# A recommender tower on one core: gathered rows and ids in two tiles by the chunk's parity, the gathers spread over all 16 units, the dense part padded to 128 rows

## The edit

Rows and ids of a chunk lie in one tile with two halves, `emb[:, c % 2]` and `ids_sb[:, c % 2]`; before, chunk 1 had a tile of its own and all others shared one. The gathers of chunk c + 2 begin behind the join of unit 8 of chunk c, and those of chunk c + 1 end behind that of unit 7, with `F * p // 16` as bounds: 2 or 3 fields a unit. Before, they began behind unit 10 with 3 a unit and ended behind unit 6. For chunk 1, whose first 24 fields are still gathered ahead of the first unit, the other 15 are spread over units 0 to 7 in place of 0 to 4. The ids of chunk c + 2 are loaded at the start of chunk c. `wt1_dense` and `dense_T` get 128 rows in place of 16, set to zero by VectorE at the start.

```diff
@@ -80,8 +80,6 @@
     TOP1_AT, TOP2_AT, TOP3_AT = (50, 51, 53, 54), (61, 63), 70
 
     DIAG_AT = ((22, 25, 28, 31), (75, 76, 77, 79), (101, 102, 104, 105), (142, 144, 147, 149))
-    GATHERS_FROM = 10
-    PER_UNIT = 3
     BEFORE_FIRST = 24
     FIELDS_A_SPLIT = 3
     SPLITS = 1 + F // FIELDS_A_SPLIT
@@ -109,7 +107,7 @@
         w2_low = sb("w2_low", [P, F, M], fp32r)
         w3 = sb("w3", [P, F, M])
         wt1 = sb("wt1", [P, 3, H1])
-        wt1_dense = sb("wt1_dense", [DC, H1])
+        wt1_dense = sb("wt1_dense", [P, H1])
         wt2 = sb("wt2", [P, M1, H2])
         wt3 = sb("wt3", [P, M2])
         bt1 = sb("bt1", [P, M1])
@@ -118,12 +116,10 @@
         own_sample = sb("own_sample", [P, J])
         own_shift = sb("own_shift", [R1, KK])
         keep = sb("keep", [R1, KK])
-        ids_sb = sb("ids_sb", [P, F], mybir.dt.int32)
-        ids_1 = sb("ids_1", [P, F], mybir.dt.int32)
-        emb = sb("emb", [P, F, D])
-        emb_1 = sb("emb_1", [P, F, D])
+        ids_sb = sb("ids_sb", [P, 2, F], mybir.dt.int32)
+        emb = sb("emb", [P, 2, F, D])
         emb_df = sb("emb_df", [P, D, F])
-        dense_T = sb("dense_T", [DC, B])
+        dense_T = sb("dense_T", [P, B])
         pair_a = sb("pair_a", [R1, N])
         pair_b = sb("pair_b", [R1, T1, N])
         prod = sb("prod", [R1, 2, N])
@@ -160,13 +156,12 @@
         filter3_in = sem("filter3_in")
         top_in = sem("top_in")
         dense_in = sem("dense_in")
-        ids_in = sem("ids_in")
-        ids_1_in = sem("ids_1_in")
-        gathered = sem("gathered")
-        gathered_1 = sem("gathered_1")
+        ids_in = [sem(f"ids_in_{i}") for i in range(2)]
+        gathered = [sem(f"gathered_{i}") for i in range(2)]
         ident_ready = sem("ident_ready")
         setup_done = sem("setup_done")
         ones_set = sem("ones_set")
+        zeros_set = sem("zeros_set")
         x0_stored = [[sem(f"x0_stored_{g}_{copy}") for copy in range(2)] for g in range(GRP)]
         pair_a_in = sem("pair_a_in")
         pair_b_in = [sem(f"pair_b_in_{i}") for i in range(len(PARTS))]
@@ -224,16 +219,9 @@
             if end:
                 end()
 
-        def rows_of(c):
-
-            return (emb_1, ids_1) if c == 1 else (emb, ids_sb)
-
         def wait_gathered(eng, c):
 
-            if c == 1:
-                eng.wait_ge(gathered_1, 16 * F)
-            else:
-                eng.wait_ge(gathered, 16 * F if c == 0 else 16 * F * c)
+            eng.wait_ge(gathered[c % 2], 16 * F * (c // 2 + 1))
 
         def has_second_next(c):
             return c + 2 < CHUNKS
@@ -242,8 +230,8 @@
 
         @block.sync
         def _(sp):
-            sp.dma_start(ids_sb[:], ids[0:P, :]).then_inc(ids_in, 16)
-            sp.dma_start(ids_1[:], ids[P:2 * P, :]).then_inc(ids_1_in, 16)
+            for c in range(2):
+                sp.dma_start(ids_sb[:, c, :], ids[c * P:(c + 1) * P, :]).then_inc(ids_in[c], 16)
             sp.dma_start(f0_fg[:, 0:F, :], f0.rearrange("(f g) m -> f g m", g=F)).then_inc(filter1_copied, 16)
             sp.dma_start(f0_fg[:, F:2 * F, :], f0.rearrange("(f g) m -> f g m", g=F)).then_inc(filter1_copied, 16)
             sp.dma_start(f0_gf[:, 0:F, :], f0.rearrange("(f g) m -> g f m", g=F)).then_inc(filter1_copied, 16)
@@ -259,7 +247,8 @@
             sp.dma_start(w3[:], AP(tensor=f2.tensor, offset=0,
                                    ap=[[M, P], [M * M, F], [1, M]])).then_inc(filter3_in, 16)
             sp.dma_start(wt1[:], W_top1[0:3 * P, :].rearrange("(k p) n -> p k n", p=P)).then_inc(top_in, 16)
-            sp.dma_start(wt1_dense[:], W_top1[3 * P:3 * P + DC, :]).then_inc(top_in, 16)
+            sp.wait_ge(zeros_set, 1)
+            sp.dma_start(wt1_dense[0:DC, :], W_top1[3 * P:3 * P + DC, :]).then_inc(top_in, 16)
             sp.dma_start(wt2[:], W_top2.rearrange("(k p) n -> p k n", p=P)).then_inc(top_in, 16)
             sp.dma_start(wt3[:], W_top3.rearrange("(k p) n -> p (k n)", p=P),
                          allow_slow_non_contiguous=True).then_inc(top_in, 16)
@@ -270,9 +259,8 @@
 
             def load_ids(c):
 
-                wait_gathered(sp, 0 if c == 2 else c - 1)
-                sp.dma_start(ids_sb[:], AP(tensor=ids.tensor, offset=P * F * c,
-                                           ap=[[F, P], [1, F]])).then_inc(ids_in, 16)
+                wait_gathered(sp, c - 2)
+                sp.dma_start(ids_sb[:, c % 2, :], ids[c * P:(c + 1) * P, :]).then_inc(ids_in[c % 2], 16)
 
             def first_group(c, g):
                 return c == 0 and g == 0
@@ -318,7 +306,7 @@
                 for copy in range(2):
                     sp.dma_start(AP(tensor=x0_twice.tensor, offset=base + copy * (F * N),
                                     ap=[[D, P // GRP], [N, F], [1, D]]),
-                                 rows_of(c)[0][P // GRP * g:P // GRP * (g + 1), :, :]).then_inc(x0_stored[g][copy], 16)
+                                 emb[P // GRP * g:P // GRP * (g + 1), c % 2, :, :]).then_inc(x0_stored[g][copy], 16)
 
             def load_x0R(c, h):
 
@@ -358,8 +346,8 @@
                         wait_gathered(sp, c + 1)
                         for of in range(GRP):
                             store_x0(c + 1, of)
-                        if has_second_next(c):
-                            load_ids(c + 2)
+                    if g == 0 and has_second_next(c):
+                        load_ids(c + 2)
                     if g == 0 and not (c == 0):
                         load_x0R(c, 1)
                     two_on = after(*after(c, g))
@@ -381,24 +369,19 @@
 
             def gather_waits(c):
 
-                if c == 1:
-                    pool.wait_ge(ids_1_in, 16)
-                elif c == 0:
-                    pool.wait_ge(ids_in, 16)
-                else:
-                    pool.wait_ge(ids_in, 16 * c)
+                pool.wait_ge(ids_in[c % 2], 16 * (c // 2 + 1))
+                if c >= 2:
 
                     for g in range(GRP):
                         for copy in range(2):
-                            pool.wait_ge(x0_stored[g][copy], 16 * c)
-                    pool.wait_ge(emb_copied, c)
+                            pool.wait_ge(x0_stored[g][copy], 16 * (c - 1))
+                    pool.wait_ge(emb_copied, c - 1)
 
             def gather(c, fields):
-                rows, index = rows_of(c)
                 for f in fields:
-                    pool.indirect_dma_start(rows[:, f, :], None, tables[f],
-                                            bass.IndirectOffsetOnAxis(ap=index[:, f:f + 1], axis=0)
-                                            ).then_inc(gathered_1 if c == 1 else gathered, 16)
+                    pool.indirect_dma_start(emb[:, c % 2, f, :], None, tables[f],
+                                            bass.IndirectOffsetOnAxis(ap=ids_sb[:, c % 2, f:f + 1], axis=0)
+                                            ).then_inc(gathered[c % 2], 16)
 
             def join(c, g, u):
 
@@ -417,9 +400,6 @@
                 pool.tensor_tensor(blocks[:, 1], blocks[:, 1], blocks[:, 0], ALU.add).then_inc(joined, 1)
                 pool.wait_ge(joined, JOINS * n + 3)
                 pool.tensor_tensor(blocks[:, 1, 0:2], blocks[:, 1, 0:2], blocks[:, 1, 2:4], ALU.add).then_inc(joined, 1)
-                if UG * g + u == GATHERS_FROM and has_second_next(c):
-
-                    gather_waits(c + 2)
                 pool.wait_ge(joined, JOINS * n + 4)
 
                 wait(pool, cross_summed, UG * (group(c, g) - 1))
@@ -435,20 +415,24 @@
             def body(c):
                 for i in range(U):
                     join(c, i // UG, i % UG)
-                    if i >= GATHERS_FROM:
-                        of, done, there = c + 2, PER_UNIT * (i - GATHERS_FROM), has_second_next(c)
+                    if i >= U // 2:
+                        of, part = c + 2, i - U // 2
                     else:
-                        of = c + 1
-                        first = c == 0
-                        done = PER_UNIT * i + (BEFORE_FIRST if first else PER_UNIT * (U - GATHERS_FROM))
-                        there = c < LASTC
-                    if there:
-                        gather(of, range(min(done, F), min(done + PER_UNIT, F)))
+                        of, part = c + 1, i + U // 2
+                    if of < CHUNKS:
+                        if part == 0:
+                            gather_waits(of)
+                        done = [F * p // U for p in (part, part + 1)]
+                        if of == 1:
+                            done = [BEFORE_FIRST + (F - BEFORE_FIRST) * p // (U // 2) for p in (i, i + 1)]
+                        gather(of, range(*done))
 
             chunks(pool, body, None)
 
         @block.vector
         def _(dve):
+            dve.memset(wt1_dense[:], 0.0).then_inc(zeros_set, 1)
+            dve.memset(dense_T[:], 0.0).then_inc(zeros_set, 1)
             dve.memset(x0R[:, :, F:FB], 1.0).then_inc(ones_set, 1)
 
             dve.wait_ge(ident_ready, 2)
@@ -574,7 +558,7 @@
```

(5 more changed lines are left out.)

## The computation

```python
x0 = e                                   # (1024, 39, 16): table_f[ids[:, f]]
xk = x0
for W in (f0, f1, f2):                   # each to 128 features
    z = einsum('bfd,bgd->bfgd', x0, xk).reshape(b, f * g, d)
    xk = einsum('bpd,pm->bmd', z, W)
    outs.append(xk)
z = sum(concatenate(outs, axis=1), axis=-1)          # (1024, 384)
h = maximum(concatenate([z, dense_ctx], 1) @ W_top1 + b_top1, 0)
h = maximum(h @ W_top2 + b_top2, 0)
y = h @ W_top3
```

## Where the time went without the edit

| what | value |
|---|---|
| time, median of 3 runs | 1362.09 us |
| profiled execution, its own time | 1357.34 us |
| its span | 1355.5 us |
| TensorE busy | 1268.2 us (94%) |
| VectorE busy | 1186.0 us (87%) |
| ScalarE busy | 860.9 us (64%) |
| GpSimd busy | 1051.4 us (78%) |
| gathers on GpSimd (line 399) | 273 + 39, 0.947 us median |
| chain that ended last | PE 39%, DVE 39%, issue 12%, ACT 4%, POOL 3% |

### One profiled run, no edit

How to read it: one execution, slowest core, us unless ns; L and a number is a source line. 1 busy time by engine, 2 the same in 40 slices (tenths; PEclk the granted TensorE clock), 3 DMA queues, 4 the chain that set the end, 5 groups by cost and what they waited for, 6 DMA issues and landing times.

```text
span 1355.5 us, 21387 instructions
## 1 busy us (share of the span) xinstructions
PE 1268.2 (94%) x5816; PEld 999.5 (74%) x5816; DVE 1186.0 (87%) x3485; ACT 860.9 (64%) x2765; POOL 1051.4 (78%) x958
## 2 busy tenths in 40 slices
PE   0089999999999999999999999999999999999997
PEld 0067777887778777787778877787777877788786
DVE  1289999889998899978998899988999889988991
ACT  1147777558665677657775576656776577765772
POOL 7778788886888868887788868888688886654562
PEclk9999999999999999999999999999999999999999
DMA  9642322113221241213221132212421132211000
GB/s 250 151 105 59 66 64 64 61 53 59 64 64 39 63 82 59 61 36 67 64 65 54 49 70 64 65 39 57 88 60 53 44 64 65 62 50 47 12 1 0
DMA packets 135633, 86.17 MB, mean 64 GB/s; under 512 B 107750, under 2 KB 116304, under 8 KB 135434
## 3 DMA queue, kind: packets, MB, share of 16 engines
q1 hardware_dynamic: 124360, 79.66, 21.7%
q0 software_dynamic: 9984, 2.58, 2.3%
q10 hardware_dynamic: 1168, 2.56, 0.6%
HBM read 77.09 MB, written 10.79 MB: 65 GB/s over the span
## 4 chain that ended last, share of the span: by engine, by line
PE 39%; DVE 39%; issue 12%; ACT 4%; POOL 3%; SPq 1%; DMA 1%; DVEq 0%; POOLq 0%
DVE scaled_y L541 28%; PE p_y L836 9%; PE p_y L838 8%; PE p_y L837 8%; PE p_top L753 5%; DVE prod_low L501 5%; DVE prod L492 5%; POOL emb L399 3%; ACT scaled_y L614 2%; PE p_cross L742 1%; PE p_x L814 1%; PE p_x L816 1%; PE p_x L815 1%; ACT x_diag L623 1%; PE p_top L777 1%
## 5 line engine op out<-in xcount | busy, mean ns | idle before, releaser
L541 DVE SCALAR_TENSOR_TENSOR scaled_y<-p_y,x0R,scaled_y 128x128 f32<-128x128 f32 x2944 | 803.8, 340 | 82.1 <-PE p_y L838 68.5
L614 ACT ACTIVATE scaled_y<-p_y,x0R 128x128 f32<-128x128 f32 x2048 | 582.6, 378 | 188.7 <-PE p_y L838 179.8
L836 PE MATMUL p_y<-w_high,x_high 128*128 128x512 f32 (+1 forms) x1280 | 551.4, 431 | 12.9 <-DVE scaled_y L541 8.8
L838 PE MATMUL p_y<-w_high,x_low 128*128 128x512 f32 (+1 forms) x1280 | 498.7, 390 | 0.0
L837 PE MATMUL p_y<-w_low,x_high 128*128 128x512 f32 (+1 forms) x1280 | 498.7, 390 | 0.0
L399 POOL DMA_INDIRECT emb<-in_tbl,ids_sb x273 | 282.6, 1035 | 79.0 <-issue 68.8
L836 PEld LDWEIGHTS p_y<-w_high,x_high 128*128 128x128 f32 x1280 | 240.8, 188 | 122.2 <-DVE scaled_y L541 62.5
L592 ACT ACTIVATE prod_high<-prod 117x512 fp32r<-117x512 f32 x224 | 143.5, 640 | 233.2 <-DVE prod L492 228.2
L838 PEld LDWEIGHTS p_y<-w_high,x_low 128*128 128x128 f32 x1280 | 240.8, 188 | 53.0
L837 PEld LDWEIGHTS p_y<-w_low,x_high 128*128 128x128 f32 x1280 | 242.0, 189 | 44.4
L417 POOL TENSOR_TENSOR scaled_y<-scaled_y 128x512 f32<-128x512 f32 x128 | 192.8, 1507 | 44.0 <-DVE scaled_y L541 31.1
(11 more groups left out here) (50 smaller groups left out, 680.6 us busy)
## 6 DMA issues: line engine op xcount, KB each, us to landing
pair_b<-x_twice SPq DMA_DIRECT2D x64, 702.0 KB
pair_a<-x_twice SPq DMA_DIRECT2D x32, 234.0 KB
pair_b<-x_twice SPq DMA_DIRECT2D x32, 234.0 KB
x_twice<-emb SPq DMA_DIRECT2D x64, 78.0 KB, 4.0
emb<-in_tbl,ids_sb POOLq DMA_INDIRECT x273
x_rows<-emb_df ACTq DMA_DIRECT2D x8, 312.0 KB, 3.5
x0R<-x_rows SPq DMA_DIRECT2D x16, 156.0 KB, 6.2
f_fg<-in_L_rec_f SPq DMA_DIRECT2D x2, 760.5 KB
```

The costliest lines, as they stand in the source:

```text
L541: dve.scalar_tensor_tensor(total, p_y[k % YBANKS][:, i * P:(i + 1) * P], x0R[:, UG * g + u, f:f + 1], total, ALU.mult, ALU.add).then_inc(s ...
L614: last = act.activation(scaled_y[:, n % RING, a, i, :], p_y[k % YBANKS][:, i * P:(i + 1) * P], ACT.Copy, scale=x0R[:, UG * g + u, BF * b + ...
L836: pe.matmul(bank, x1_high[:, g % 2, columns], high, start=True, stop=False)
L838: pe.matmul(bank, x1_low[:, g % 2, columns], high, start=False, stop=True).then_inc(y_ready, 1)
```

## A guess before measuring

It took TensorE as the limit in units 0 to 7 of a chunk and VectorE from unit 8; copy waits of 6 x 4.0 + 3 = 27 us, other terms zero, gave 1388 us, range 1372 to 1397.

## Measured

New time over old: 1.0392, so slower.

The changed kernel takes 1414.89 us (median of 4 runs, 1413.69 to 1415.97) for 1361.28 us (4 runs, 1359.98 to 1363.49) before: 1.0392 times as long, 95% interval 1.0374 to 1.041, or 53.6 us more. The profiled execution took 1415.15 us, with a span of 1413.3 us.

What follows compares the result with a forecast made beforehand.

Steps and rivals of the forecast that it cites:

- The copy waits for the last gathers: Early in unit 8, ScalarE's copy of the next chunk's rows stands still some 4.2 us; 27 us over seven chunks.
- this join cannot end earlier: Unit 7's join, ending at 474.68 before the last three gathers, can hardly end earlier, as it waits for unit 7's products.
- prod_low stands behind the copy: After ScalarE's copy, prod_high moves to about 481.8, so VectorE's prod_low starts some 4 us late.
- nothing wins the time back in units that VectorE limits: From unit 8 on VectorE limits, so the some 4 us lost are not won back before the chunk ends.
- GpSimd's lighter units ... shorten no wait of the others: In GpSimd's units, 2 or 3 gathers for 3 shorten no other engine's wait; no time in the sum.
- Padding ... leaves the number of columns as it was ...: 0: Dense part padded to 128 rows: same columns, and two memsets at the start, where VectorE waits anyway; 0.
- The way to the other side: GpSimd joins unit 7 early, TensorE and ScalarE queues hide much of the wait: about 1358 us; no separate chance given.
- The stores nine microseconds later: Stores of the rows go out some 9 us later, but their pairs are wanted only four units on.

Runs made afterwards that it cites:

- the late end alone: Kernel before, gathers still 3 a unit but begun behind unit 11, so ended behind unit 7 in chunks 1 to 6: 1402.59 us, 1.0308 times before.

## Looking back

### Why the prediction was wrong

The forecast was 1388 us, 27 us more than before, and the kernel took 1414.9, 53.6 us more. The direction and the first cause were right; one term that it set at zero was as large as the one it saw, and another zero was a gain of 10 us.

**The main cause.** Moving the gathers costs 65 us (1349.9 us with the gathers at their old places in an otherwise changed kernel, 1414.9 with the new ones), in two nearly equal parts. Here the products are VectorE's `prod` and `prod_low`, 448 instructions that each read two tiles of 117 x 512. The first, 31.3 us, is the missed deadline: with ScalarE's copy of the rows eight blocks later, and nothing else changed, the kernel took 1383.6 us. The second, 33.7 us, is the distance from there to 1349.9 us: VectorE's products of the first layer stand longer behind GpSimd's additions (157 of the 448 took over 0.8 us, for 126 with the old places). Those products took 36.7 us more, 35.7 of them in groups 2 and 3 of the chunks, and these two groups took 34.2 us longer. The padding gives about 10 us back.

**The copy waits for the last gathers: right.** The forecast took the end of unit 7's join, three gathers of 3.6 us and 1.3 us of landing, and came to a wait of 4.2 us a chunk and 27 us in all (with the 1362.1 us of before that makes 1389, 1 us above its own 1388). The trace has 4.3 us for the three gathers, 1.3 us of landing and waits of 4.75 to 4.99 us in six chunks and 3.64 in the first, 32.8 us together; taking them away gave 31.3 us. That this join cannot end earlier, that prod_low stands behind the copy, and that nothing wins the time back in units that VectorE limits were also borne out: prod_low waited 35.1 us in all.

**What a wait costs beyond itself: left out, and not shown apart.** TensorE stood still for 4.2 us behind a copy, and its granted clock was 0.70 and 0.74 in the six microseconds after, between its level of 1.2 GHz and that of 2.4. Yet taking 32.8 us of waits away gave back 31.3 us and no more, though the products then took 6.1 us more. Where the late end alone was put into the kernel before, 31.6 us of waits cost 41.3 us; 7.1 us of that were in group 3, where no copy waits and the products took 8.4 us more. So most of that surplus is the cause below once more, and what the clock adds was not measured by itself.

**"GpSimd's lighter units ... shorten no wait of the others": the step that failed.** The forecast put GpSimd's new order at 0; it cost 33.7 us. It asked only whether that order would shorten a wait. It did not ask whether VectorE's own instructions would take longer. They do: the 448 products with two inputs in SBUF took 394.4 us before, 415.3 in the changed kernel and 421.4 with the copy moved out of the way, for 384.7 with the old places of the gathers. (The 9.7 us between before and the last come with the padding, whose kernel has 385.7, and stand in group 1, where TensorE is the limit, so they gave no time.) The sign was to be had from the trace of before: the products' mean was 902 and 859 ns where the shortest took 673, and all 228 that took over 720 ns ended 0.50 to 0.60 us behind one of GpSimd's additions. That the additions are what lengthens them is shown: with memsets in their place, and all gathers and transfers kept, the products took 680 ns each. In the stretches that VectorE limits this goes straight into the time: group 3 of chunks 0 to 5 took 38.85 us for 35.5 with the old places, with or without the copy's wait, and that of chunk 6, beside which no gathers are issued, 35.3 in all of them. The Trainium skill, "SBUF — State Buffer", section "SBUF: two separate sides", says that VectorE and GpSimd share one pair of ports as an exclusive lock, and that a VectorE operation with two SBUF inputs meets it only against a GpSimd operation that reads SBUF. By that rule, the traces agree: 680 ns beside memsets, which read nothing, and up to 1.98 us in the same kernel with the additions. The same section of the Trainium skill gives the ports to whichever operation starts first. GpSimd's additions do stretch behind a product, to 2.29 us from 1.26, but a product that began 0.10 us ahead of an addition still ended 0.56 us behind it, so the starts in the trace do not tell which one goes first.

Why the products stand longer with these gathers is only partly known. It is not their number: spread over 15 units in place of 16, with the same 3, 2, 3, 2 in units 12 to 15, the products of group 3 took 11.6 us and not 15.0. That spread has one gather more ahead of that group, which shifts GpSimd's additions against VectorE's products, and the kernel took 1364.4 us. Of the 14.5 us that this spread still costs over the old places, the products show 6.4; 10.7 us stand in group 0, where TensorE waits longer for VectorE's sums, and why is open. So is the price of the copy's later place by itself, which was not tried with the old places of the gathers. It can only be in the 14.0 us by which group 2 is longer, as group 3, with 20.2 us, has no copy and took the same with the copy at either place.

**"Padding ... leaves the number of columns as it was ...: 0": a gain of 10 us, not 0.** The padding alone took the kernel from 1361.5 to 1351.4 us. A pair of matmuls over 16 rows between ones over 128 held TensorE up by 0.36 us more than the padded pair does, four times a chunk, in units that TensorE limits. The busy rows hid it, 0.32 us the mean for 0.275, since most of the loss is in the distance to the next matmul. The Trainium skill, "TensorE: Matmul & The Clock Gate", section "Why this matters for your kernels", has a single matmul over 32 rows take the same time as one over 128; for 16 rows in a run of 128-row matmuls the trace differs, and the measurement decides.

**The way to the other side** (GpSimd so early that the wait is hidden, 1358 us) did not come: unit 7's join is bound by unit 7's own products. The second of its five additions waited 1.32 us for ScalarE's scaled products.

**The stores nine microseconds later: right.** VectorE waited 22.2 us for the pairs in all, for 21.0 before, and TensorE's waits show none for them.

By terms, the sum would have been 27 for the wait (31 measured), 0 for the gathers' order and what it does to the products (34 measured), and 0 for the padding (-10 to -11 measured).

### What to carry to other kernels

Where another engine's work has a fixed place in a tight schedule, look not at how evenly it is spread but at two things: the last piece's distance to the instruction that needs it (here 5.4 us to spare, and moving one unit of 10 us broke it), and which of its instructions the limiting engine will run beside. A mean duration well above the shortest one of the same shape, 902 for 673 ns here, says that instructions of that group are being held up, and that a reordering of the other engine can move the time where the held engine is the limit. Where it is not, it costs nothing: group 1 took 45.04 us with 11.7 us of products and with 9.5. And judge a small matmul by the start of the one behind it, not by its own duration.

### What the runs showed of the hardware that was not expected

- A VectorE `tensor_tensor` of 117 x 512 with both inputs in SBUF takes 0.67 to 0.69 us alone and up to 2.40 us beside a GpSimd addition (kernel before; 1.97 us in the changed one), ending 0.50 to 0.60 us behind it. Beside GpSimd's memsets and gathers it keeps its 0.68 us.
- The hold works both ways: a GpSimd addition of 128 x 512 took 1.26 us at the least and up to 2.29 us where a product ran first.
- A pair of matmuls with 16 rows and 128 columns, between matmuls over 128 rows, takes 0.36 us more of TensorE's time than the same pair padded with zeros to 128 rows.
- Behind a standstill of TensorE of 4.2 us the granted clock was 0.70 and 0.74 in the next two windows of 3 us; around one of 6.0 us in the kernel with the late end alone the windows show 0.54, 0.50 and 0.82.
